# Moving one stack load to another queue, and the choice, ranks and reciprocal to later steps

## What was changed

The k stack's load of the batch two ahead is issued by SyncE, behind the load of the numerators, and no longer by ScalarE at (2, 0). The three parts of the choice stand at (1, 2), (1, 3) and (1, 4) of VectorE and not all at (1, 2). The count of ranks on TensorE goes from (1, 9) to (2, 3), the reading of ranks, placing of rows and of shares from (2, 0), (2, 1), (2, 1) to (2, 1), (2, 2), (2, 3), and the reciprocal of the denominators from (2, 2) to (2, 4). ScalarE's exponential for the odds goes from (1, 8) to (2, 0). The scatters of rows start two slots later on GpSimd, so that the last two of each batch fall in the next step, and the padding rows of the first chunk are stored at the end of the step before.

```diff
--- before.py
+++ after.py
@@ -419,6 +419,16 @@
                 src = qk_parts[w][:, p:p + 1, :].to_broadcast([P, len(places), T])
                 sp.dma_start(dst, src).then_inc(s_pst[w][b.buf], 16)
 
+            def load_stack(b, w):
+
+                parts, stack = parts_dram[w][b.buf], (q_stack, k_stack)[w][b.buf]
+                sp.wait_ge(s_pst[w][b.buf], PARTS * 16 * (b.round + 1))
+                sp.wait_ge(s_zero[b.buf], 1)
+                wait(sp, s_sc, exps(b.plus(-STACK), QUADS - 1, EB - 1))
+                for e in range(2):
+                    src = parts.rearrange("n d h t -> (n d) h t")[:, G * e:G * (e + 1)]
+                    sp.dma_start(stack[HALF * e:HALF * e + MAX_ROW], src).then_inc(s_stk[b.buf], 16)
+
             def store_heads(b, g):
 
                 sp.wait_ge(s_oc, quad(b, g) + 1)
@@ -493,12 +503,10 @@
                 if prev.exists:
                     store_heads(prev, 3)
                     load_heads(prev)
-                    if b.exists:
-                        store_recip(prev)
-                if b.num == B - 1:
-                    sp.wait_ge(s_padi, 1)
-                    for x in range(X):
-                        store_padding(0, x)
+                if far.exists:
+                    load_stack(far, 1)
+                if prev.exists and b.exists:
+                    store_recip(prev)
                 if b.exists:
                     store_heads(b, 0)
                     store_heads(b, 1)
@@ -509,6 +517,10 @@
                             at = HALF * e + MAX_ROW + p
                             sp.dma_start(q_stack[nxt.buf][at:at + 1].rearrange("o g (i t) -> o (g i) t", i=TT),
                                          max_parts[G * TT * e:G * TT * (e + 1), p, :]).then_inc(s_nmd[nxt.buf], 16)
+                if b.num == B - 2:
+                    sp.wait_ge(s_padi, 1)
+                    for x in range(X):
+                        store_padding(0, x)
 
             over_batches(sp, B, step)
 
@@ -545,6 +557,8 @@
                 store_out(b)
             for u in range(2 * RB):
                 sp.wait_ge(s_o[u], 16 * len(range(u, B, 2 * RB)))
+
+        FIRST_SCATTER = 14
 
         @block.gpsimd
         def _(pool):
@@ -584,7 +598,7 @@
             ones_in_stack(pool, 0)
 
             def step(b):
-                prev, far, done = b.plus(-1), b.plus(2), b.plus(-2)
+                prev, far, done, late = b.plus(-1), b.plus(2), b.plus(-2), b.plus(-3)
                 if isinstance(b.num, int) and 0 < far.num < STACK:
                     ones_in_stack(pool, far.num)
 
@@ -604,9 +618,11 @@
                         wait_apart(pool, s_exp, exps(b, g, 2 * v + 1), s_passed_pool)
                         pool.affine_select(out=blocks, in_=blocks, compare_op=ALU.is_ge, fill=0.0, base=0,
                                            pattern=pattern, channel_multiplier=-1).then_inc(s_tri, 1)
-                    place = TRI * g + v - (TRI * QUADS - TT * TOP)
-                    if place >= 0 and done.exists:
-                        scatter(done, place)
+                    slot = TRI * g + v
+                    if slot >= FIRST_SCATTER and done.exists:
+                        scatter(done, slot - FIRST_SCATTER)
+                    if slot < TT * TOP - (TRI * QUADS - FIRST_SCATTER) and late.exists:
+                        scatter(late, TRI * QUADS - FIRST_SCATTER + slot)
 
                 def last_part(w):
 
@@ -858,7 +874,7 @@
                     transpose_x1(done)
                 if (g, k) == (1, 5) and done.exists:
                     gate_logits(done)
-                if (g, k) == (1, 9) and done.exists:
+                if (g, k) == (2, 3) and done.exists:
                     count_ranks(done)
                 if (g, k) == (3, 4) and nxt.exists:
                     pe.wait_ge(s_rm, nxt.num + 1)
@@ -1013,8 +1029,8 @@
                             before = far.plus(-1)
                             wait(act, s_pst[w][before.buf], PARTS * 16 * (before.round + 1))
                             act.activation(qk_parts[w][:, 0, :], misc[:], ACT.Copy).then_inc(s_hi, 1)
-                        if (g, k) in ((1, 4), (2, 0)) and far.exists:
-                            load_stack(far, g - 1)
+                        if (g, k) == (1, 4) and far.exists:
+                            load_stack(far, 0)
                         if ob.exists and k == 1 and og % 2 == 0:
                             act.wait_ge(s_pv, quad(ob, og) + 1)
                             if og == 0:
@@ -1027,7 +1043,7 @@
                             act.activation(max_parts[:, 0, :], misc[0:H * TT, 0:P], ACT.Copy, scale=-1.0).then_inc(s_nm0, 1)
                         if (g, k) == (1, 3) and done.exists:
                             copy_x1T(done)
-                        if (g, k) == (1, 8) and done.exists:
+                        if (g, k) == (2, 0) and done.exists:
                             make_odds(done)
                         if (g, k) == (0, 3) and done.exists:
 
@@ -1324,14 +1340,17 @@
                             dve.tensor_tensor(qk_rest[w][:], misc[:], qk_parts[w][:, 0, :], ALU.subtract).then_inc(s_rest, 1)
                         if (g, m) == (1, 2) and done.exists:
                             choose_largest(done)
+                        if (g, m) == (1, 3) and done.exists:
                             choose_index(done)
+                        if (g, m) == (1, 4) and done.exists:
                             choose_mark(done)
-                        if (g, m) == (2, 0) and done.exists:
+                        if (g, m) == (2, 1) and done.exists:
                             rank(done)
-                        if (g, m) == (2, 1) and done.exists:
+                        if (g, m) == (2, 2) and done.exists:
                             place_rows(done)
+                        if (g, m) == (2, 3) and done.exists:
                             place_shares(done)
-                        if (g, m) == (2, 2) and prev.exists:
+                        if (g, m) == (2, 4) and prev.exists:
                             invert_denominators(prev)
                         if (g, m) == (0, 2) and done.exists:
                             normalize_x1(done)
```

## The computation

```python
Q = (x @ Wq.T).reshape(b, t, h, d)                       # 16 heads of 8
latent_k, latent_v = x @ Wk_down.T, x @ Wv_down.T        # 64 wide
q_lat = jnp.einsum('bthd,hdl->bthl', Q, q_to_latent)
logits = jnp.einsum('bthl,bsl->bhts', q_lat, latent_k) / math.sqrt(l)
attn = softmax(where(causal, logits, -1e30))
heads = einsum('bhtl,hld->bthd', attn @ latent_v, v_up)
x = layernorm(x + heads.reshape(b, t, h * d) @ Wout.T)
top_logits, sel = top_k(x @ w_gate, 2)                   # of 8 experts
probs = softmax(top_logits)
y_e = (silu(x @ w1[e]) * (x @ w3[e])) @ w2[e]            # for the two experts chosen
x = layernorm(x + sum(probs * y_sel))
```

## Baseline

| what | value |
| --- | --- |
| time, median of 3 | 1068.16 us |
| profiled execution, its own time | 1065.39 us |
| its span | 1063.6 us |
| TensorE busy | 892.5 us, 84% |
| VectorE busy | 736.3 us, 69% |
| ScalarE busy | 602.0 us, 57% |
| GpSimd busy | 547.4 us, 51% |
| chain that ended last | PE 52%, DVE 15%, ACT 8%, DMA 7%, issue 7%, POOL 7% |
| k stack load, issue to landing | 6.7 us (x32, on ScalarE's queue) |

### Profiler output for the unedited kernel

How to read it: one execution, slowest core, us unless ns; L and a number is a source line. 1 busy time by engine, 2 the same in 40 slices (tenths; PEclk the granted TensorE clock), 3 DMA queues, 4 the chain that set the end, 5 groups by cost and what they waited for, 6 DMA issues and landing times.

```text
span 1063.6 us, 23501 instructions
## 1 busy us (share of the span) xinstructions
PE 892.5 (84%) x7527; PEld 451.1 (42%) x7527; DVE 736.3 (69%) x1827; ACT 602.0 (57%) x1357; POOL 547.4 (51%) x714
## 2 busy tenths in 40 slices
PE   3478888898798888988889888889799999999890
PEld 1233334344343343433434434342267655666550
DVE  2475668887878787888778888864256555556983
ACT  1106666666566665665656657656455544555567
POOL 3013233646635646365464654654555577657763
PEclk9957889889999897998988999986799999999995
DMA  3445258463663644635446364321322233325556
GB/s 105 98 87 129 75 132 245 123 138 123 141 147 118 147 127 111 146 113 146 128 114 145 124 134 133 87 70 38 115 79 70 68 87 96 92 78 145 167 166 178
DMA packets 123446, 126.71 MB, mean 119 GB/s; under 512 B 22940, under 2 KB 103330, under 8 KB 120256
## 3 DMA queue, kind: packets, MB, share of 16 engines
q1 hardware_dynamic: 110528, 83.11, 27.3%
q10 hardware_dynamic: 4096, 25.17, 12.5%
q0 software_dynamic: 8704, 16.93, 4.8%
HBM read 59.66 MB, written 65.75 MB: 118 GB/s over the span
## 4 chain that ended last, share of the span: by engine, by line
PE 52%; DVE 15%; ACT 8%; DMA 7%; issue 7%; POOL 7%; SPq 2%; ACTq 1%; DVEq 0%; POOLq 0%
PE attn L786 12%; PE maxs L909 9%; DVE part_max L1207 8%; PE maxs L734 6%; PE score L927 5%; PE score L709 5%; ACT probs L993 4%; PE misc L851 4%; POOL expert_rows L648 3%; PE maxs L920 2%; DMA parts_k<-k_parts 2%; POOL probs L605 2%; PE misc L855 2%; PE misc L829 1%; PE maxs L759 1%
## 5 line engine op out<-in xcount | busy, mean ns | idle before, releaser
L993 ACT ACTIVATE probs<-score 128x512 f32<-128x512 f32 x640 | 364.4, 599 | 265.5 <-PE score L709 254.3
L1207 DVE TENSOR_REDUCE part_max<-maxs 128x8 f32<-128x1024 f32 x320 | 387.1, 1219 | 150.6 <-PE maxs L761 145.1
L605 POOL TENSOR_SCALAR_AFFINE_SELECT probs<-probs 128x512 f32<-128x512 f32 (+1 forms) x320 | 175.5, 549 | 333.3 <-ACT probs L993 331.6
L709 PE MATMUL score<-q_stack,k_stack 51*128 51x512 bf16 (+3 forms) x1024 | 256.1, 320 | 28.6 <-ACT probs L993 22.4
L734 PE MATMUL maxs<-k_stack,q_stack 48*128 48x512 bf16 (+3 forms) x1024 | 225.7, 325 | 40.9 <-DVE part_max L1207 24.8
L786 PE MATMUL attn<-probs,v_aug 128*32 128x512 f32 (+3 forms) x2048 | 222.0, 510 | 4.6 <-DVE heads_out L1319 2.8
L674 POOL DMA_INDIRECT expert_results<-q_stack,res_to x144 | 141.6, 983 | 98.5 <-issue 48.0
L734 PEld LDWEIGHTS maxs<-k_stack,q_stack 48*128 48x128 bf16 x1024 | 73.4, 98 | 210.0 <-issue 116.0
L759 PE MATMUL maxs<-ahead,rows_of 64*128 64x256 bf16 (+1 forms) x640 | 159.7, 270 | 0.0
L909 PE MATMUL maxs<-w,k_stack 128*128 x288 | 151.8, 609 | 0.8 <-ACT k_stack L1045 0.8
L648 POOL DMA_INDIRECT expert_rows<-image,row_i x128 | 126.7, 990 | 26.3 <-issue 24.7
(11 more groups left out here) (163 smaller groups left out, 1058.9 us busy)
## 6 DMA issues: line engine op xcount, KB each, us to landing
heads<-heads_out SPq DMA_DIRECT2D x64, 256.0 KB, 2.7
q_stack<-parts_q ACTq DMA_DIRECT2D x32, 384.0 KB, 5.5
k_stack<-parts_k ACTq DMA_DIRECT2D x32, 384.0 KB, 6.7
rows<-expert_rows SPq DMA_DIRECT2D x144, 65.0 KB
probs<-expert_results SPq DMA_DIRECT2D x32, 256.0 KB, 3.4
parts_q<-q_parts SPq DMA_DIRECT2D x16, 384.0 KB, 2.5
parts_k<-k_parts SPq DMA_DIRECT2D x16, 384.0 KB, 2.5
x<-_attn_hidden_states_dram SPq DMA_DIRECT2D x16, 256.0 KB, 3.0
```

The source lines that it names most:

```text
L605: pool.affine_select(out=blocks, in_=blocks, compare_op=ALU.is_ge, fill=0.0, base=0, pattern=pattern, channel_multiplier=-1).then_inc(s_tr ...
L709: return pe.matmul(bank[:, c0:c0 + T - P * j], ks[lo:lo + R, HP * g + pr, P * j:P * j + P], qs[lo:lo + R, HP * g + pr, P * j:T], start=sta ...
L993: act.activation(probs[:, g % 2, k, :], score[:, k % 2], ACT.Exp).then_inc(s_exp, 1)
L1207: dve.tensor_reduce(part_max[:, kind, :, at:at + 4], maxs[:, (g * MB + m) % 2].rearrange("p c (i t) -> p c i t", t=P), AX.X, ALU.max)\
```

## Expected

TensorE (84% busy) and VectorE (69%) were taken to wait for each other in turn through attention; 1.3 us a batch saved, 18 us, against 12 us added wait gave 6 us faster: 1062 us, between 1047 and 1078.

## Measured

The edit cost 0.91% of the run time.

The changed kernel took 1074.1 us (median of 7, 1070.38 to 1082.31) against 1066.1 us for the kernel before on the same chip (median of 7, 1062.62 to 1069.76). The ratio is 1.0091, with a 95% interval of 1.0061 to 1.0122: slower by 0.9%, some 10 us, where 6 us faster was forecast. The profiled execution was one of the slower ones, 1081.76 us with a span of 1080.0 us, so differences between the two traces are larger than the measured one. A ratio leaves out the disturbed runs of its kernel, so it can stand on the other side of 1 from the quotient of two medians.

The account below looks back on a forecast made before the run.

Parts of the forecast that it names:

- the gain of the moved choice and placing: Attention batches: TensorE's wait for the choice, about 0.7 us a batch, goes; placing no longer ahead of a maximum, 0.3 us more.
- that wait should go: TensorE's stop at the rank count until the choice is made, 9.5 us in 13 waits, about 0.7 us a batch.
- 0.3 us a batch more: Estimated gain because the placing operations no longer stand in one row ahead of a maximum on VectorE.
- perhaps 0.3 us a batch: The k stack's two issues took 0.78 us of ScalarE's queue, of which perhaps 0.3 us reached the scores.
- still ahead of its first use: The k stack, issued about 1 us later behind the numerators, would still come ahead of its first use.
- about 0.8 us more wait a batch: Later reciprocal delays the broadcast load, which ends last before the heads' product; TensorE waits longer, 12 us in all.
- The way to the other side: Store and broadcast take 3 us each under traffic; TensorE waits 2.5 us more per projection, 38 us against 18, giving 1088 us.

## Afterwards

### Why the prediction was wrong

**Outright: the moved choice block is the main cause**, that is choice, ranks, placing, odds, scatters and padding at their new places. The changed kernel was 0.9% slower (ratio 1.0091). The same kernel without this block was 1.4% faster than the kernel before (0.9857), and this block alone on the kernel before made it 0.9% slower (1.0086). It was slower with it in all four settings of the other two parts, by 0.6, 0.9, 1.5 and 2.3% of the kernel before. The k stack's move gained in all four (0.6 to 1.8%). The later reciprocal cost 0.8 and 1.0% beside the moved choice, and without it 0.4% and, with the k stack moved, minus 0.9%.

The profiled executions say the same of the block. These are ten steps of attention, the same 3890 matmuls in each, of the kernel before and of seven kernels with one, two or all three parts of the change; ScalarE and (2, 2) are the old queue and place, SyncE and (2, 4) the new ones:

| k stack's load, reciprocal | block before: ten steps, TensorE busy, not busy, clock | block moved: the same |
| --- | --- | --- |
| ScalarE, (2, 2) | 433.3, 376.9, 56.4 us, 0.925 | 440.1, 382.1, 57.9 us, 0.903 |
| SyncE, (2, 2) | 429.0, 375.4, 53.7 us, 0.924 | 440.9, 383.2, 57.7 us, 0.896 |
| ScalarE, (2, 4) | 433.8, 378.7, 55.1 us, 0.921 | 447.2, 386.6, 60.6 us, 0.893 |
| SyncE, (2, 4) | 432.5, 375.3, 57.1 us, 0.925 | 444.8, 385.2, 59.7 us, 0.896 |

With the block moved the ten steps take 7 to 13 us more in every row, and most of it, 5.2 to 9.9 us, is TensorE busy for longer with the same matmuls at a lower granted clock; 1.5 to 5.5 us is time in which it stands.

**The failed step: the gain of the moved choice and placing.** Of TensorE's wait for the choice, 0.7 us a batch, the prediction said "that wait should go", and for the placing it added "0.3 us a batch more"; together about 1 us a batch was counted as time gained. The wait itself did go for the most part: with the block alone moved, it fell from 9.5 to 3.0 us. The time was not gained, as TensorE's wait for VectorE's maxima rose from 24.8 to 47.5 us and the kernel became 0.9% slower. Before, the choice stopped TensorE once for 0.7 us in the middle of the batch, and the placing of rows and shares was done after the second maximum of the third quad. Moved, the placing of rows follows the third maximum of that quad and that of shares the fourth, and VectorE reaches the row maxima and the fourth quad without having caught up. This is VectorE's timeline at the end of the third quad, before (PE is TensorE, DVE VectorE):

```profile
450.12 1.22 DVE L1207 TENSOR_REDUCE part_max<-maxs 128x8 f32<-128x1024 f32 x1 [0.37 <-PE maxs L761]
451.26 0.54 DVE L1289 RECIPROCAL rden<-denom 128x64 f32<-128x64 f32 x1
452.16 2.51 DVE L1207 TENSOR_REDUCE part_max<-maxs 128x8 f32<-128x1024 f32 x2 [0.36 <-PE maxs L761]
454.71 0.22 DVE L1362 TENSOR_REDUCE row_max<-part_max 128x16 f32<-128x64 f32 x1
```

and with the block alone moved:

```profile
454.07 0.28 DVE L1184 TENSOR_TENSOR picked<-row_of,chosen_bf 128x32 f32<-128x32 f32 x2
454.39 0.22 DVE L1187 TENSOR_REDUCE row_f<-picked 128x8 f32<-128x64 f32 x1
454.53 0.54 DVE L1293 RECIPROCAL rden<-denom 128x64 f32<-128x64 f32 x1
455.70 1.23 DVE L1211 TENSOR_REDUCE part_max<-maxs 128x8 f32<-128x1024 f32 x1 [0.62 <-PE maxs L765]
456.84 0.16 DVE L1194 TENSOR_SCALAR odds<-odds 128x4 f32<-128x4 f32 x1
...
457.74 0.17 DVE L1204 CAST row_i<-row_f 128x8 uint32<-128x8 f32 x1
457.82 1.22 DVE L1211 TENSOR_REDUCE part_max<-maxs 128x8 f32<-128x1024 f32 x1
459.07 0.22 DVE L1369 TENSOR_REDUCE row_max<-part_max 128x16 f32<-128x64 f32 x1
```

and TensorE's matmuls that waited in these stretches, two before and two with the block moved:

```profile
454.73 0.33 PE L734 MATMUL maxs<-k_stack,q_stack 48*128 48x384 bf16 x1 [0.17 <-DVE part_max L1207]
456.81 0.39 PE L734 MATMUL maxs<-k_stack,q_stack 48*128 48x512 bf16 x1 [0.88 <-DVE part_max L1207]
...
459.09 0.33 PE L738 MATMUL maxs<-k_stack,q_stack 48*128 48x384 bf16 x1 [0.68 <-DVE part_max L1211]
461.21 0.39 PE L738 MATMUL maxs<-k_stack,q_stack 48*128 48x512 bf16 x1 [1.03 <-DVE part_max L1211]
```

The last two maxima of the quad ran back to back before (2.51 us); now the placing of shares, 1.0 us from 456.84, stands between them. From 455.70 to 461.7 VectorE has no idle time of note. TensorE waits for it at the same two places as before, but for 0.68 and 1.03 us and not for 0.17 and 0.88 us. Over ten batches, the waits of TensorE for VectorE's maxima that lie 28 to 36 us behind the start of a step rose from 11.2 us to 24.5 us. Those at 20 to 24 us, where the choice now stands between maxima, rose from 3.4 to 7.3 us, against 5.1 us less wait for the choice.

**Where the gain went.** Summed over the timeline from 180 to 690 us, the idle time ahead of TensorE's matmuls is nearly the same in both: 63.9 us before, 64.4 us with the block moved (choice 8.8 to 2.8 us, exponentials 12.1 to 6.7, heads' product 6.5 to 0, VectorE's maxima 17.3 to 38.7). What was saved at several places came back as waits for VectorE. A step took 43.33 us before and 44.01 us with the block moved. Idle time per step is 63.9 x 43.33 / 510 = 5.43 us and 64.4 x 44.01 / 510 = 5.56 us; so 0.55 of the 0.68 us more are TensorE busy with the same matmuls for longer, that is, at a lower clock.

**The clock.** The prediction had no term for it. The granted clock is given as a share of the full 2.4 GHz, so that TensorE's lower level, 1.2 GHz, is 0.50. Here are views of one step from 16 us behind its start, first before, then with the block moved (columns: stretch and its length, busy us and instructions of PE, PEld, DVE, ACT, POOL, granted clock, DMA share, GB/s):

```profile
527.00:531.00 4.00, 3.26 (x64) 1.94 (x56) 3.85 (x19) 2.11 (x6) 1.04 (x2) 1.00 0.78 201
531.00:539.00 8.00, 6.97 (x92) 2.99 (x84) 7.65 (x17) 5.84 (x12) 4.81 (x8) 1.00 0.78 139
539.00:545.00 6.00, 4.37 (x41) 1.46 (x33) 5.04 (x9) 3.48 (x8) 5.26 (x8) 0.86 0.47 152
545.00:551.00 6.00, 5.73 (x64) 2.82 (x60) 3.83 (x7) 2.76 (x5) 4.28 (x6) 0.86 0.20 60
```

```profile
529.50:533.50 4.00, 4.00 (x58) 2.19 (x59) 3.11 (x13) 2.42 (x5) 1.04 (x2) 1.00 0.98 220
533.50:541.50 8.00, 6.96 (x92) 3.19 (x91) 6.75 (x17) 5.74 (x12) 3.54 (x7) 1.00 0.88 162
541.50:547.50 6.00, 3.23 (x34) 1.67 (x32) 5.73 (x15) 3.11 (x6) 3.57 (x6) 0.79 0.33 111
547.50:553.50 6.00, 6.00 (x41) 2.17 (x39) 3.20 (x6) 1.95 (x4) 4.02 (x5) 0.64 0.22 73
```

In the third stretch TensorE is busy 3.23 of 6 us where it was busy 4.37; in the fourth its granted clock is 0.64 where it was 0.86, and it is busy throughout. As means over ten steps, of stretches that lie so many us behind the step's start:

| stretch | 22 to 24 | 24 to 26 | 26 to 28 | 28 to 30 | 30 to 32 | 32 to 34 | 34 to 36 | 36 to 38 |
| --- | --- | --- | --- | --- | --- | --- | --- | --- |
| before, busy share | 0.70 | 0.96 | 1.00 | 0.84 | 0.89 | 0.72 | 0.84 | 0.83 |
| before, clock | 0.82 | 0.68 | 0.67 | 0.87 | 0.92 | 0.91 | 0.86 | 0.88 |
| block moved, busy share | 0.89 | 1.00 | 0.95 | 0.72 | 0.50 | 0.65 | 0.87 | 0.98 |
| block moved, clock | 0.75 | 0.72 | 0.78 | 0.92 | 0.92 | 0.74 | 0.67 | 0.61 |
| whole change, busy share | 0.84 | 1.00 | 0.99 | 0.52 | 0.61 | 0.67 | 0.95 | 0.95 |
| whole change, clock | 0.80 | 0.71 | 0.86 | 0.98 | 0.96 | 0.71 | 0.60 | 0.66 |
| k stack's load alone moved, busy share | 0.89 | 1.00 | 0.92 | 0.40 | 0.88 | 0.92 | 0.96 | 0.91 |
| k stack's load alone moved, clock | 0.84 | 0.85 | 0.90 | 0.93 | 0.79 | 0.61 | 0.68 | 0.83 |

In these rows the clock falls from its upper level, 2.4 GHz, towards 1.2 GHz behind the stretches in which TensorE stood. Before, a step has one clearly low stretch, 24 to 28; with the block moved it has two, 22 to 28 and 32 to 38. A pause by itself is not the loss: with the k stack's load alone moved, TensorE is busy 0.40 of one stretch and the clock falls to 0.61 behind it, but the stretch ahead of it stays at 0.84 to 0.90, and these ten steps are the shortest of all, 429.0 us at 0.924. Over the ten whole steps the granted clock was 0.925 before, 0.903 with the block moved, 0.896 with the whole change, and 0.925 with the stack and the reciprocal moved and the choice left. The Trainium skill, TensorE: Matmul & The Clock Gate, section on the HAM clock gate, says that a hardware block sets the clock by how busy TensorE has been recently; these rows agree with it. That the pauses bring the low clock is read from this order of events; no run took the one away without the other. The mean over a whole run hides it: it was 0.910 with the block moved against 0.906 before, as the first 100 us, where TensorE is busy for 58 to 59 us, had 0.99 against 0.81.

**The k stack's move, "perhaps 0.3 us a batch", 4 us.** Right in sign, and of about the right size on the kernel before: alone it took 1057.6 us against 1063.54 us. TensorE's wait for ScalarE's exponentials fell from 22.4 to 13.7 us with it, as the freed queue would have it; no run shows that this is where the gain comes from, as the wait for VectorE's maxima fell too, from 24.8 to 14.2 us. That the stack would land "still ahead of its first use" was wrong: it is issued behind a heads store of the batch before that must first have landed, and TensorE stopped for it in most batches, 35.2 us in all against 14.8. This did not show in the time, since the wait replaces one for VectorE: with the whole change but the stack's load issued ahead of the denominators' load, TensorE waited 11.8 us less for the stack and 13.3 us more for VectorE's maxima, at 1077.8 us against 1074.1.

**The later reciprocal, "about 0.8 us more wait a batch" at the projection, 12 us.** The chain was read rightly as far as GpSimd: the broadcast became what the heads' product waits for, 20.9 us in 13. The next link held in sign and was mis-sized: with all else the same, the later reciprocal raised TensorE's wait for the product by 1.1 us on the kernel before (9.6 to 10.7), by 7.1 us with the k stack moved (4.9 to 12.0), by 6.0 us with the block moved (1.4 to 7.4) and by 3.2 us with both (1.7 to 4.9). In the whole change this is hidden, as the block alone had taken the wait from 9.6 to 1.4 us; in it the scatters start later and the projection comes later in the step (38.67 us behind its start against 37.97 us), and which of the two did it is open. Alone on the kernel before, the later reciprocal took 1068.12 us, ratio 1.0041 (0.9997 to 1.0085), less than the 12 us and not clear of zero.

Beside the moved choice and the moved stack the later reciprocal cost 0.8%, some 9 us (ratio 1.0091 against 1.0007), more than the 3.2 us of that wait. Why stays open: an extra reciprocal of the same size on VectorE at the late place cost nothing (ratio 0.9992), and with the reciprocals' store held as late the times spread too widely to decide. In the profiled executions the ten steps took 440.0 and 440.2 us in these two, 440.9 us with the early reciprocal and 444.8 us in the whole change, so neither the later chain nor VectorE's work alone shows the loss. Without the moved choice, the reciprocal's minus 0.9% rests on four executions, and the profiled ten steps speak against it: 432.5 us with it and 429.0 us without.

**The way to the other side** named in the prediction, TensorE waiting 2.5 us more at every projection, is not what happened: it waited there 4.9 us in all, and the loss comes with the moved block.

Also open: the block was run as a whole, so that the shares of the choice, the ranks, the placing, the scatters and the padding in it were not taken apart; what points to VectorE is where TensorE waited. Why the stack's move gains more with the late reciprocal (1.8%) than with the early one (0.6%) was not pursued. And the 1.4% gained without the block is not found in the steps: the profiled ten steps took 432.5 us against 433.3 us, and what that execution gained lies ahead of them.

### What to carry to other kernels

Where two engines are nearly full and wait for each other in turn, a wait that is removed at one place can come back at the next place where the slower one is behind; forecast the idle time of the whole step, not the row that disappears. In this kernel, small work spread out to end just ahead of a boundary with its own dense work did worse than short bursts earlier, even if a burst stopped TensorE visibly. Read the granted clock over the whole step, and not behind one pause or over the whole run: here most of the loss was in slower matmuls. And switch the parts of a change one by one in both directions: with the reciprocal alone undone the loss was gone, and yet another part was the larger one.

### What the runs showed of the hardware

- TensorE's granted clock differed between orders of the same instructions. Over the same ten attention steps it was 0.921 to 0.925 in the four kernels without the moved block, whose 3890 matmuls kept TensorE busy for 375.3 to 378.7 us, and 0.881 to 0.903 in the seven with it, at 381.6 to 387.7 us.
- The mean clock over a stretch in which TensorE often stands says little of the time: in the first 100 us it was 0.81 and 0.99 in two kernels, with TensorE busy for 58.0 and 58.8 us.
- The effects of the parts did not add up in the ratios: the reciprocal's move went from -0.9% to +1.0% of the kernel before, by what else was moved; the -0.9% rests on four executions.
- A second reciprocal of 128x64 on VectorE each batch, of the same form as the one of 0.54 us, made no difference that could be measured (ratio 0.9992, 0.9957 to 1.0028), beside VectorE's 69% busy share.
